# Other slots for the fills, first maxima and last maxima of a fused attention and expert kernel

### Which function is being tuned?

```python
def _L0_xattn_ref(x_to, x_from, Wq, bq, Wk, bk, Wv, bv, Wo, bo):
    q = jnp.einsum('btf,hfd->bhtd', x_to, Wq) + bq[None, :, None, :]
    k = jnp.einsum('bsf,hfd->bhsd', x_from, Wk) + bk[None, :, None, :]
    v = jnp.einsum('bsf,hfd->bhsd', x_from, Wv) + bv[None, :, None, :]
    scores = jnp.einsum('bhtd,bhsd->bhts', q, k) / jnp.sqrt(jnp.float32(DH))
    attn = jax.nn.softmax(scores, axis=-1)
    out = jnp.einsum('bhts,bhsd->bhtd', attn, v)
    concat = jnp.transpose(out, (0, 2, 1, 3)).reshape(out.shape[0], out.shape[2], H * DH)
    return concat @ Wo.T + bo

def _L0_ffn_ref(x, gate_kernel, w0_kernel, w1_kernel, wo_kernel):
    gate_logits = jnp.einsum('ble,en->bln', x, gate_kernel)
    top_k_weights, top_k_indices = jax.lax.top_k(gate_logits, TOP_K)
    softmax_probs = jax.nn.softmax(top_k_weights.astype(jnp.float32), axis=-1)
    ...
    layer_w0 = jnp.einsum('ble,neh->blnh', x, w0_kernel)
    layer_w1 = jnp.einsum('ble,neh->blnh', x, w1_kernel)
    layer_mult = jax.nn.silu(layer_w0) * layer_w1
    intermediate = jnp.einsum('blnh,nhe->blne', layer_mult, wo_kernel)
    return jnp.einsum('blne,bln->ble', intermediate, weights)

x = x + jnp.tanh(g_xattn[0]) * _L0_xattn_ref(_layernorm(x), ctx_1024, ...)
x = x + jnp.tanh(g_ffn[0]) * _L0_ffn_ref(_layernorm(x), ...)
```

### What does the change do?

The change moves steps and alters no arithmetic. Both fills of the query rows (`pad_queries`) stand at the head of DVE's program. The statistics of the last batch move behind the first group's `mt`, and the inverse deviation of batches 1 to 3 moves from there to just ahead of the second batch's normalisation. The first group's maxima are sent before the stacks of groups 2 and 3. For batches 0 to 2 the second normalisation comes 0.3 (batch 2) or 0.7 slots later, and `xt2`, `gate` and `rank` come 0.7 slots later (batch 2) or 1.1, 1.1 and 0.9 slots later (batches 0 and 1). The last batch's 64 `max` units take 3.3 slots a group instead of 4 and start at slots 39.5, 42.9, 46.3 and 49.7 instead of 40.5, 44.5, 48.5 and 52.5; its third stack stands 0.6 slots earlier. With it, the last row of maxima stands at slot 53.6 instead of 57.1, and the third batch's `rank` at 55.3 instead of 54.6.

```diff
--- before.py
+++ after.py
@@ -251,13 +251,13 @@
             return turned_slot(b) + (1 if b >= B - 2 else 1.7)
 
         def input_slot(b):
-            return projected_slot(b) + (1.8 if b >= B - 2 else 2.3)
+            return projected_slot(b) + (2.5 if b >= B - 2 else 3.4)
 
         def gate_slot(b):
             return input_slot(b) + (1.2 if b >= B - 2 else 2)
 
         def rank_slot(b):
-            return gate_slot(b) + (1.1 if b >= B - 2 else 1.7)
+            return gate_slot(b) + (1.1 if b >= B - 2 else 1.5)
 
         def max_slots(q):
 
@@ -265,6 +265,9 @@
                 return -0.9, -0.8
             if q == 1:
                 return -0.6, 0.5
+            if q >= NG * (B - 1):
+                first = NG * TT * (B - 1) - 8.5 + 3.4 * (q - NG * (B - 1))
+                return first, first + 3.3
             return TT * q - 7.5, TT * q - 3.5
 
         def placed_slot(q):
@@ -438,11 +441,11 @@
                 jobs.append((projected_slot(b) + 0.8, 3, store_base, b, 0))
                 for g in range(NG):
                     q = NG * b + g
-                    when = TT * q - (11.95 if g == NG - 1 else 10.8) if b else g - NG - 2
+                    when = TT * q - (11.95 if g == NG - 1 else 11.4 if b == B - 1 and g == 2 else 10.8) if b else g - NG - 2 + (g >= 2)
                     jobs.append((when, 0, stack_keys, b, g))
                     jobs.append((when, 0.5, stack_queries, b, g))
 
-                    jobs.append((placed_slot(q) if q else -3.5, 1, maxima, b, g))
+                    jobs.append((placed_slot(q) if q else -4.2, 1, maxima, b, g))
             jobs.append((rank_slot(B - 2) + 4, 4, first_entries, B - 1, 0))
             for _, _, job, b, g in sorted(jobs, key=lambda j: (j[0], j[1], j[3], j[4])):
                 job(b, g)
@@ -669,7 +672,7 @@
             first_deviation(TT, TILES)
             act.wait_ge(s_zero, 16 * 3)
             parts = {high_slot(n): n for n in range(3 * NE)}
-            norms = {int(input_slot(b) - 0.2): b for b in range(B - 1)}
+            norms = {int(projected_slot(b) + 1.5): b for b in range(B - 1)}
             choices = {int(rank_slot(b)): b for b in range(B - 1)}
             for n in range(2 * B * SLOTS):
                 if n >= 2:
@@ -873,14 +876,10 @@
                     step(nc.vector.tensor_tensor(used[:, :], used[:, :], ntile[:, :], ALU.min))
 
             nc.vector.memset(PV[:, :], 0.0).then_inc(s_pz, 1)
+            for r in range(2):
+                nc.vector.memset(QS[64 * r + 32:64 * r + 64, :, :], 0.0).then_inc(s_qpad, 1)
             dve.wait_ge(s_x0, 16)
             stats(0, TT, s_stats)
-
-            def pad_queries(r):
-
-                nc.vector.memset(QS[64 * r + 32:64 * r + 64, :, :], 0.0).then_inc(s_qpad, 1)
-
-            pad_queries(0)
             inverse_deviation(0, TT, s_sqrt, 1)
             normalise(0, s_xn)
             dve.wait_ge(s_qkbias, 16 * 2)
@@ -906,21 +905,21 @@
                 u = order[n]
                 kind, b = u[0], u[1]
                 if n and order[n - 1] == ("mt", 0, 0):
+                    stats(TT * (B - 1), TILES, s_stats)
                     other_preparations()
-                    inverse_deviation(TT, TILES, s_sqrt, 2)
                 for b1 in range(1, B):
                     if n == unit_after(prepared(b1) + 0.1):
+                        if b1 == 1:
+                            inverse_deviation(TT, TILES, s_sqrt, 2)
                         normalise(b1, s_xn)
                 for b1 in range(B - 1):
-                    if n == unit_after(input_slot(b1) - 0.3):
+                    if n == unit_after(input_slot(b1) - 0.7):
                         second_normalise(b1)
-                if u == ("q", 0, 0):
-                    pad_queries(1)
                 if u == ("q", 0, 1):
                     empty_entries()
                 if u == ("v", 0, 0):
                     dve.wait_ge(s_x, 16)
-                early_stats = [("v", 0, 0), ("v", 0, 1), ("max", 0, 0, 0, 0)]
+                early_stats = [("v", 0, 0), ("v", 0, 1)]
                 if u in early_stats:
                     t = TT * (early_stats.index(u) + 1)
                     stats(t, t + TT, s_stats)
```

### What did one profiled run look like?

One profiled execution on the slowest core, in us unless ns is written; L12 is line 12 of the kernel. 1 busy time (PEld: TensorE's weight loads), 2 busy tenths in 40 slices (PEclk: granted clock), 3 DMA queues, 4 the chain that ended last, 5 costly groups with the idle time before them and its releaser, 6 DMA issues.

```text
span 589.5 us, 9074 instructions
## 1 busy us (share of the span) xinstructions
PE 492.2 (83%) x2730; PEld 243.8 (41%) x2730; DVE 388.1 (66%) x859; ACT 267.9 (45%) x325; POOL 225.9 (38%) x187
## 2 busy tenths in 40 slices
PE   4668999989887679978866965789899999999993
PEld 2312334333443223433222411246556666666662
DVE  6998797967768667778946670047856655666551
ACT  7204666965657465675735635623412222222220
POOL 7220342322304433312441061323565766545533
PEclk9856999989989889998979878989989999999998
DMA  8331114321322441323242105123245543434322
GB/s 264 113 92 60 36 52 135 102 72 37 100 75 95 63 65 36 97 75 99 56 71 71 38 1 37 19 71 71 49 36 38 73 75 55 60 50 72 55 30 35
DMA packets 35229, 40.23 MB, mean 68 GB/s; under 512 B 12624, under 2 KB 28816, under 8 KB 35184
## 3 DMA queue, kind: packets, MB, share of 16 engines
q0 software_dynamic: 12544, 24.95, 21.5%
q1 hardware_dynamic: 22640, 14.71, 10.0%
HBM read 23.25 MB, written 10.02 MB: 56 GB/s over the span
## 4 chain that ended last, share of the span: by engine, by line
PE 36%; DMA 19%; DVE 17%; issue 15%; POOL 5%; SPq 3%; ACT 2%; POOLq 1%; DVEq 0%; ACTq 0%
DMA out<-E,filled 13%; PE PV L1161 8%; PE WB L1091 7%; PE SC L1147 6%; DVE mx L953 4%; PE WB L1077 4%; SPq L383 3%; DMA WE<-nat 3%; PE WB L1112 3%; POOL E L570 2%; POOL out L583 2%; DMA WE<-small 2%; DVE nat L939 2%; DVE nat L938 2%; PE WB L1084 1%
## 5 line engine op out<-in xcount | busy, mean ns | idle before, releaser
L953 DVE TENSOR_REDUCE mx<-WB 128x1 f32<-128x512 f32 x256 | 164.0, 682 | 40.5 <-PE WB L1091 40.2
L680 ACT ACTIVATE E<-SC 128x1024 f32<-128x1024 f32 x128 | 126.1, 1021 | 96.5 <-PE SC L1147 96.1
L1091 PE MATMUL WB<-KS,WE 128*128 128x512 f16 x256 | 101.7, 423 | 39.7 <-DVE mx L953 15.9
L512 POOL TENSOR_TENSOR WE<-stage,WE 128x1024 f16<-128x1024 f32 x24 | 51.0, 2124 | 187.2 <-ACT stage L642 169.0
L1147 PE MATMUL SC<-WE,KS 128*128 128x512 f16 x256 | 83.1, 414 | 10.8 <-DMA WE<-small 8.9
L583 POOL DMA_INDIRECT out<-E,filled x39 | 61.8, 1585 | 71.3 <-ACT E L711 56.7
L1091 PEld LDWEIGHTS WB<-KS,WE 128*128 128x128 f16 x256 | 23.7, 102 | 127.8 <-DVE mx L953 59.8
L1161 PE MATMUL PV<-E,V 128*17 128x512 f32 x512 | 72.3, 639 | 0.6 <-ACT E L680 0.6
L704 ACT ACTIVATE E<-SC 128x512 f32<-128x512 f32 x39 | 23.3, 597 | 92.8 <-PE SC L1048 92.7
L1046 PE MATMUL SC<-WE,nat 128*128 x156 | 60.5, 388 | 5.4 <-DVE nat L1006 5.1
L1047 PE MATMUL SC<-WE,nat 128*128 x156 | 60.5, 388 | 0.0
(11 more groups left out here) (149 smaller groups left out, 727.2 us busy)
## 6 DMA issues: line engine op xcount, KB each, us to landing
stage<-in_w POOLq DMA_DIRECT2D x16, 512.0 KB, 4.2
stage<-in_wo POOLq DMA_DIRECT2D x8, 512.0 KB, 4.4
KS<-nat SPq DMA_DIRECT2D x96, 32.0 KB, 2.1
WE<-nat SPq DMA_DIRECT2D x96, 32.0 KB, 2.0
c<-in_ctxT POOLq DMA_DIRECT2D x4, 512.0 KB, 4.6
out<-X SPq DMA_DIRECT2D x4, 512.0 KB, 3.1
rows_by_token<-xn SPq DMA_DIRECT2D x4, 512.0 KB, 2.8
X<-in_x SPq DMA_DIRECT2D x1, 1536.0 KB, 10.6
```

Source lines behind the costliest of these rows:

```text
L512: nc.gpsimd.tensor_tensor(WE[:, e, 2 * m + 1, :], part_stage(n), WE[:, e, 2 * m, :], ALU.subtract).then_inc(s_wsplit, 1)
L680: nc.scalar.activation(E[:, n % 4, :, :], SC[:, n % 2, :, :], ACT.Exp, scale=SCORE_SCALE).then_inc(s_exp, 1)
L953: last = nc.vector.reduce_max(mx[:, g % 2, tt, (j % 2) * 2 + j // 2:(j % 2) * 2 + j // 2 + 1], src, AX_X)
L1091: last = nc.tensor.matmul(dst, QS[:, pair, P * tt:P * (tt + 1)], KS[:, pair, r, :], start=True, stop=True)
```

### How fast was the old version?

| what | before |
|---|---|
| time, median of 3 runs | 591.8 us (590.98 to 592.68) |
| the profiled execution's own time | 591.21 us |
| its span in the profile | 589.5 us |
| PE busy | 492.2 us (83%) |
| DVE busy | 388.1 us (66%) |
| ACT busy | 267.9 us (45%) |
| POOL busy | 225.9 us (38%) |

### What did the forecast say?

The prediction took the kernel around the change as bound by its order, not one busy engine. It added 2.5 us at the start and 7.5 us at the end: 10 us, from 591.8 to 581.8 us, range 575.0 to 588.5 us.

### What happened to the run time?

The kernel now needs 0.63% less time.

The changed kernel took 589.01 us where the kernel before took 592.51 us (medians of 20 runs each). The ratio is 0.9937, with a 95% interval of 0.9915 to 0.9959: faster by 0.6%, about 3.7 us (3.5 us between the medians).

What follows compares the result with a forecast made beforehand.

Steps and rivals of the forecast that it cites:

- the start: Before attention's first scores: 1.4 us for earlier first maxima and 1.1 us net for the held-up step, together 2.5 us.
- the end: End of attention: 16.5 us of PE stops removed, less 3 us for denser maxima and 6 us for ScalarE: 7.5 us.
- the second: The end of attention, where an earlier stack and earlier last maxima were to leave a gain of 7.5 us.
- three stops: PE's stops at the end: 6.03 us for a stack, 4.97 us for listing tiles, 5.46 us for last maxima; all go.
- The third stop: PE's 6.03 us stop near the end for a stack, to be removed by sending that stack earlier.
- its unlikely other side: Last group's maxima 1.7 slots after its stack: two 6 us waits plus late weight load, 594 us; slower by over 0.3%: 0.06.
- ScalarE then stops for about 6 us: After slot 60: last weight load moves ahead only some 3 us, slot 60 comes before 358 us, so ScalarE waits 6 us.
- Denser maxima give back about 3 us: End of attention: more closely placed maxima ask more of VectorE and return about 3 us of the 16.5 us.
- the experts follow the end of attention: After attention: the experts are bound by PE and follow attention's end, so its gain carries to the kernel's end.

Runs made afterwards that it cites:

- the start alone: Kernel before with only both fills first, last statistics and inverse deviation later, first maxima ahead of two stacks; attention slots as before: 585.46 us, ratio 0.9976.
- the second profile: Profile of the changed kernel run again without edits, from an execution of 580.47 us; that run measured 584.78 us, ratio 0.9935 to the kernel before.
- both waits undone: Changed kernel with third batch's placements behind the last weight load and second batch's placements later, clear of the last group's stack: 568.81 us, ratio 0.9655.

### Why was the prediction right or wrong?

The change made the kernel faster, as forecast, but by about 3.7 us instead of 10 us. The forecast added 2.5 us from the start and 7.5 us from the end. The step that failed is the second: moving the last batch's maxima did not gain but lost, and the later routing, to which the forecast gave nothing, won that back. The small gain is the difference of these two large parts. With the start alone the kernel took 585.46 us against 587.8 us of the kernel before (ratio 0.9976). With the start and the later second normalisation, its transposes, gate and rank, but the last batch's maxima in their old slots, it took 571.65 us against 588.09 us (ratio 0.9736). With the maxima moved as well the ratio was 0.9935 (584.78 us against 587.8 us). So the start is worth about 1.4 us, the later routing steps about 14 us, and the moved maxima cost 2.0%, about 12 us (some 8 to 16 us by the intervals). That loss is the main cause of the measured outcome, and it is made of waits: in two profiles of the changed kernel PE stops 8.7 to 15.4 us for the last group's stack (its keys and queries, sent by the SP queue) and ScalarE 10.0 to 12.2 us for the last weight load, where the kernel with the old maxima has 3.3 us and nothing, and in their place 5.4 us for the tile list and 3.2 us for the last maxima. The difference is 7 to 16 us. The parts hold in this order; the maxima moved without the later routing were not tried.

- The forecast gave no time at all to the later slots of the second normalisation and the routing. This was its largest omission. That it had the right sign all the same was luck: what it did count, the start and the end, measured 1.4 - 12, a loss. PE had run into these steps too early: it stood 8.8 us in three waits for normalised rows and 9.1 us in six for routing steps of VectorE. With the later slots 1.9 and 4.8 us are left. The waits stood in the trace of before as well, as 8.8 us in three waits for `xn`; the forecast had read only the stops at the end.
- The forecast took three stops away at the end, 16.5 us. Two went: in the changed kernel PE has no stop for the tile list (4.97 us) or the last row of maxima (5.46 us), and slots 52 to 60 fell from 48.7 to 26.3 us, though 8.8 us of that is less busy time of PE, whose `max` units had moved to earlier slots and whose granted clock rose from 0.81 to 0.99.
- The third stop, 6.03 us for the third group's stack, did not go: it passed to the last group's stack and grew to 8.7 to 15.4 us. The maxima were placed 1.7 slots behind the earliest start of that stack, and eight placements of the second batch's entries (GpSimd's indirect transfers, which write each token's place in the experts' lists) were under way while it was sent. Its transfers then took 8.3 to 9.4 us to land. With those placements 1.6 to 3.1 slots later, and nothing else changed, they landed in 2.0 to 2.2 us, the stop was 3.6 us, and the kernel took 575.12 us where the changed kernel took 584.78 us. The forecast had named such stack waits, but only as its unlikely other side.
- "ScalarE then stops for about 6 us" for the last weight load was the right mechanism with too small a size: 10.0 to 12.2 us. The forecast let routing gain some 3 us on slot 60. It did not look at what is fixed: the load stands behind the eight placements of the third batch, and from the first of them (346.47 us) to the load's landing (369.51 us) pass 23.0 us, as against 23.5 us before, while slots 56 to 60 now take 10.3 us. In the second profile the load landed some 10 us earlier than before (354.9 against 365.0 us), but slot 60 came 24 us earlier (344.2 against 368.4 us; in that set of runs the kernel before was 5 us faster as a whole), where the forecast had 10 us. With the load issued ahead of these placements it landed in 3.7 us, the stop was gone, and the kernel took 573.88 us.
- "Denser maxima give back about 3 us" could not be settled. Slots 32 to 48 took 91.9 to 93.0 us instead of 84.9 us, and 84.9 us again with the maxima back, but with the units that came from later slots PE's busy time rose by 6.0 us and VectorE's by 6.4 us. What the closer units cost beyond that was not measured by itself.
- The start was put at 2.5 us and gave 1.4 us (interval from 2.9 us gained to nothing). The part on the statistics held: the first maxima start at 27.06 instead of 28.23 us. But both fills of the query rows (1.76 us each) in a row moved the first statistics to 6.02 us, a small step behind them was held up for 2.38 us, and the first normalised rows came 1 us later than before.
- That the experts follow the end of attention held: from the end of attention to the end of the span there were 589.5 - 378.7 = 210.8 us before and 593.3 - 381.4 = 211.9 us after.

With both waits undone the kernel took 568.81 us. That is only 0.8%, or 5 us, below the kernel that keeps the old maxima (0.9655 against 0.9736, with overlapping intervals), so it is not shown that moving the maxima gains anything even then. The two later positions of the placements were not tried with the old maxima.

Left open: why eight placements slow other transfers this much, and why the wait for the stack differs so from run to run (8.7, 13.3 and 15.4 us in three profiles). Whether it makes a part of the spread of the changed kernel, 584.18 to 595.63 us in 20 runs, was not tested.

### What carries over to other kernels?

When a stop on the critical path is removed, list what else is timed against the same point and does not move with it: here a chain of placements and a load of 23 us, which a 48.7 us stretch had hidden and a 26.3 us stretch did not. Small indirect transfers should not be in flight when something urgent is sent, and a large load that will be waited for belongs ahead of them. And units placed 0.7 to 1.1 slots later, so that their inputs are ready when PE reaches them in its fixed order, can be worth more (14 us here, together with 0.3 to 0.7 slots for the normalisation itself) than a visible long stop.

### What did the runs show of the hardware?

Placements of entries, which move 8 bytes for each of 128 tokens, slow transfers of both other kinds. A 512 KB load took 8.5 to 11.1 us to land behind eight of them (four profiles), and 3.7 us ahead of them. Transfers of 32 KB on the SP queue landed in 8.3 to 9.4 us beside them and in 2.0 to 2.2 us without (one profile each, medians). The Trainium skill, page "DMA: Bandwidth & Descriptors", section "Queues, rings and completion order", says that a DMA engine takes turns between the queue rows that have work, one packet at a time. By that rule another queue shares the engines with the placements and is no full shelter from them, and the trace agrees with its 9.4 us against 2.2 us. The same page, section "Specifications", says that transfers under 512 bytes are done as read-modify-write; no run here shows whether that is the reason.

A small step of VectorE can be held for the length of a GpSimd instruction. The step at 7.87 us, on 4 elements in each partition, took 2.38 us and ended at 10.25 us; two GpSimd fills ran from 3.16 to 10.23 us:

```profile
3.16 7.07 POOL L482 MEMSET KS<- 32x4096 f16 x2
```

The same form took 0.17 us at 23.10 us. The Trainium skill, page "SBUF — State Buffer", section "Who interferes with whom", says that such a scalar step can claim a port pair that VectorE shares with GpSimd, and that the later of the two then waits for the whole of the other's instruction. The trace agrees: the step ended 0.02 us after the fill. In the kernel before, with the same two fills at the same times, a step of this kind started at 9.57 us, took 0.68 us and ended at 10.25 us as well.

The step of 2.35 us in the kernel before shows it once more, which the forecast had not traced: it ran from 40.18 to 42.53 us, and an addition of GpSimd from 40.17 to 42.50 us.

```profile
40.17 2.33 POOL L528 TENSOR_TENSOR X<-X,bo_b 128x1024 f32<-128x1024 f32 x1 [21.29 <-DVE bo_b L897]
```

In its new place the same step met no such instruction and took 0.17 us.
